# A graph-network kernel whose six VectorE loops are written out step by step

## The diff under test

`run_steps` takes a further argument, and the six calls for VectorE pass `loop=False`. VectorE's steps are then all written straight, with constants in place of semaphore targets worked out from a loop counter. Its operations, their order and their waits are the same. The programs of the other engines and the DMA queues keep their loops.

```diff
-def run_steps(eng, count, stages, unroll=SLOTS):
+def run_steps(eng, count, stages, unroll=SLOTS, loop=True):
...
-    if turns == 0:
+    if turns == 0 or not loop:
         for n in range(count + deepest):
             straight(n)
         return
...
             run_steps(v, NB, [(5, args_self), (2, compare), (5, args_both), (6, weigh_src), (5, top(0)), (6, weigh_dst), (5, top(1)), (6, weigh_one), (5, top(2)),
...
-                              (6, divided), (6, biased)], DEEP)
+                              (6, divided), (6, biased)], DEEP, loop=False)
...
-                              (6, total), (6, inverse), (6, divided), (6, biased), (6, residual)], DEEP)
+                              (6, total), (6, inverse), (6, divided), (6, biased), (6, residual)], DEEP, loop=False)
...
-                              (1, take_moments)], DEEP)
+                              (1, take_moments)], DEEP, loop=False)
...
-            run_steps(v, NG, [(2, scale), (5, add_ffn), (1, centre), (0, take)])
+            run_steps(v, NG, [(2, scale), (5, add_ffn), (1, centre), (0, take)], loop=False)
...
-            run_steps(v, NG, [(0, gated)])
+            run_steps(v, NG, [(0, gated)], loop=False)
...
-                run_steps(v, NG, [(2, normalise), (6, residual), (0, take_stats)], 2 * SLOTS)
+                run_steps(v, NG, [(2, normalise), (6, residual), (0, take_stats)], 2 * SLOTS, loop=False)
```

## What the kernel has to compute

```python
h = maximum(layernorm(x), 0)
loops: src, dst = edges + one self edge per node
def gatv2(x, W_l, W_r, att, bias):                 # twice, 4 heads of 32
    xl, xr = x @ W_l, x @ W_r
    e = einsum(leaky_relu(xl[src] + xr[dst], 0.2), att)
    ex = exp(e - segment_max(e, dst)[dst])
    return segment_sum(ex / segment_sum(ex, dst)[dst] * xl[src], dst) + bias
x = x + relu(gatv2(relu(gatv2(h, ...)), ...))
h = maximum(layernorm(x), 0)
# edge attention on h, original edges only
hn = layernorm(h, ln1);  Q, K, V = hn @ WQ.T, hn @ WK.T, hn @ WV.T
xi = relu(Q[dst] + K[src] + s_concat @ WS.T);  alpha = segment_softmax(xi @ w_a, dst)
z = segment_sum(alpha * (V[src] + xi @ WE.T), dst) * (1 + sigmoid(deg * w_g + b_g))
y = h + z
y2 = y + gelu(layernorm(y, ln2) @ ffn_w1.T + b1) @ ffn_w2.T + b2
s = sigmoid(relu(mean(y2, 0) @ se_w1.T + c1) @ se_w2.T + c2)
out = x + y2 * s
```

## Baseline

| what | value |
|---|---|
| device time, median of three | 6289.17 us |
| profiled execution: its time / its span | 6296.68 us / 6294.9 us |
| PE, DVE, ACT, POOL busy, whole span | 5222.4, 5191.7, 3432.4, 3334.7 us |
| 100 to 800 us (dense pass) | DMA share 0.98 to 0.99, DVE busy 632 of 700 us |
| 1400 to 1700 us (first attention layer) | PE busy 276.1, DVE 229.6 of 300 us, PEclk 0.94 |
| 3100 to 4000 us (edge attention) | ACT busy 846.0, DVE 768.4 of 900 us |
| 5000 to 5850 us (feed-forward) | PE busy 812.7, DVE 803.5 of 850 us, PEclk 1.00 |
| 5900 us to the end (final scaling) | DMA share 1.03, DVE busy 272.3 of 395 us |
| VectorE idle before L1718 in the feed-forward, "issue" | 17.6 us in 44 pieces |
| instruction queues q14 and q8 | 2.54 and 0.75 MB, 0.1% of the DMA engines each |

### One profiled run, no edit

One profiled execution on the slowest core, in us unless ns is written; L12 is line 12 of the kernel. 1 busy time (PEld: TensorE's weight loads), 2 busy tenths in 40 slices (PEclk: granted clock), 3 DMA queues, 4 the chain that ended last, 5 costly groups with the idle time before them and its releaser, 6 DMA issues. The chain is left out here.

```text
span 6294.9 us, 122405 instructions
## 1 busy us (share of the span) xinstructions
PE 5222.4 (83%) x24185; PEld 3430.6 (54%) x24185; DVE 5191.7 (82%) x22411; ACT 3432.4 (55%) x8453; POOL 3334.7 (53%) x3183
## 2 busy tenths in 40 slices
PE   4999979999996999999478888886999999999400
PEld 2555556666665888888356666663444444444200
DVE  5999957777775888888688888877999999999676
ACT  3666656666663333333199999993455544554200
POOL 1222277777772777777567777763444444444200
PEclk8999989999997888888688888898999999999755
DMA  6999966766663444444233333322222222222599
GB/s 208 357 363 359 366 187 215 214 207 208 207 210 105 144 144 142 142 143 145 78 83 89 89 89 88 88 71 88 95 95 98 97 95 95 98 97 95 218 402 392
DMA packets 781616, 1055.16 MB, mean 168 GB/s; under 512 B 230869, under 2 KB 387196, under 8 KB 781260
## 3 DMA queue, kind: packets, MB, share of 16 engines
q1 hardware_dynamic: 670956, 835.86, 39.5%
q0 software_dynamic: 82080, 164.62, 9.2%
q10 hardware_dynamic: 28224, 51.39, 2.1%
HBM read 494.48 MB, written 573.46 MB: 170 GB/s over the span
## 5 line engine op out<-in xcount | busy, mean ns | idle before, releaser
L1745 PE MATMUL f_pH<-f_hT,F1T 128*128 128x512 f32 x1568 | 706.4, 593 | 0.0
L1751 PE MATMUL f_pF<-f_GT,F2T 128*128 128x512 f32 x1568 | 705.4, 592 | 0.0
L1666 POOL TENSOR_TENSOR f_r<-f_vu,half 128x4 f32<-128x4 f32 x196 | 199.6, 1018 | 792.5 <-DVE f_vu L95 792.5
L507 ACT ACTIVATE g_signs<-g_pF,g_FB 128x392 f32<-128x392 f32 x784 | 454.0, 586 | 273.9 <-PE g_pF L469 269.9
L1778 ACT ACTIVATE f_GT<-f_pH,fb 128x512 f32<-128x512 f32 x784 | 538.8, 687 | 100.7 <-PE f_pH L1745 98.5
L225 POOL DMA_INDIRECT e_XX<-tab_x,e_IB x392 | 418.6, 1068 | 170.4 <-issue 130.5
L2293 POOL TENSOR_TENSOR rstd<-vpe,half 128x4 f32<-128x4 f32 x196 | 205.2, 1047 | 570.6 <-DVE vpe L95 570.6
L225 POOL DMA_INDIRECT g_XS<-tab_xx,g_IB x392 | 405.3, 1034 | 155.0 <-issue 121.9
L1270 POOL DMA_INDIRECT tab_z<-e_O,e_OB x392 | 406.8, 1038 | 149.5 <-issue 146.4
L849 POOL DMA_INDIRECT tab_x<-g_O,g_OB x392 | 405.1, 1034 | 144.7 <-issue 143.2
L225 POOL DMA_INDIRECT g_XD<-tab_xx,g_IB x392 | 411.6, 1050 | 124.0 <-issue 121.6
(11 more groups left out here) (476 smaller groups left out, 16109.0 us busy)
## 6 DMA issues: line engine op xcount, KB each, us to landing
tab_xx<-X SPq DMA_DIRECT2D x196, 512.0 KB, 4.7
tab_st<-g_ST SPq DMA_DIRECT2D x196, 272.0 KB, 3.1
X<-in_x SPq DMA_DIRECT2D x196, 256.0 KB, 4.6
tab_h<-H1N SPq DMA_DIRECT2D x196, 256.0 KB, 4.5
tab_x<-X SPq DMA_DIRECT2D x196, 256.0 KB, 4.7
tab_z<-g_zero SPq DMA_DIRECT2D x98, 512.0 KB
f_X<-tab_x SPq DMA_DIRECT2D x196, 256.0 KB, 2.7
f_Z<-tab_z SPq DMA_DIRECT2D x196, 256.0 KB, 2.9
```

The source lines that it names most:

```text
L507: act.activation(signs[:, i], pF[0:EP, 0:T], ACT.Sign, bias=FB[:, st.wslot, t, 2 + i:3 + i], scale=-1.0, accum_out=raw[:, st.slot, t, i:i ...
L1745: nc.tensor.matmul(pH[c][:, :], k.F1T[:, c], hT[:, st.slot % 2], start=True, stop=True).then_inc(up_done, 1)
L1751: last = nc.tensor.matmul(pF[:, :], k.F2T[:, c], GT[:, st.slot % 2, c], start=c == 0, stop=c == 3)
```

## Measured

Faster: a run takes 1.0% less time than it did.

The kernel takes 6230.57 us after the change (median of four runs, 6223.7 to 6235.27), against 6289.52 us for the kernel before in the same comparison: 59 us less. The measured ratio is 0.9898, with a 95% interval from 0.9887 to 0.9910; on 6290 us that is 64 us, about 1%. It is not the quotient of those two medians, which is 0.9906. The larger sets of runs of the kernel before that stand beside the experiments have medians of 6295.02 (17 runs) and 6294.25 us (13 runs), and 6230.57 us is 0.9898 and 0.9899 of these.

The account below looks back on a forecast made before the run. The prediction took VectorE's "issue" idle time, once per loop turn, as removable where TensorE, ScalarE or DMA did not set the pace: 42 + 4 + 17 + 10 - 3 = 70 us less, or 6219 us, range 6165 to 6265 us.

Parts of the forecast that it names:

- 42 us for the first attention layer: First attention layer: nine or ten loop turns, each losing 4.5 us of its gap, make about 42 us to gain.
- 4 for the second: Second attention layer: TensorE is busy throughout, so most of 24.9 us idle is slack; 4 us counted as gain.
- 17 for the edge attention: Edge attention: ScalarE is busy 94% of the time, so half of 35.1 us idle, 17 us, counted as gain.
- 10 for the feed-forward pass: Feed-forward pass: TensorE and VectorE both about 95% busy, so 10 us of 17.6 us idle counted as gain.
- less 3 for fetching: VectorE's straight code: fetched once for every step instead of once per loop, counted as a cost of 3 us.
- the visible idle time, 17.6 us: Feed-forward pass: VectorE idle time the trace puts down to "issue", once per loop turn, 17.6 us, taken as removable.
- The 4.5 us per turn: First attention layer: of one 4.86 us gap, 4.5 us are lost and only 0.4 us caught up.
- Counting half of the gaps: Edge attention: half of up to 35.1 us of VectorE's idle time at loop turns taken as gain, 17 us.
- Dense pass and final scaling: nothing forecast: Dense pass and final scaling: held by the DMA engines, shares of 0.98 and more, so no gain.
- The fear that fetching straight code through full DMA engines would hold VectorE up: Dense pass and final scaling: two stages of about 1200 us grow 10%, giving 6340 us; slower by over 0.2%: chance 0.08.

## Afterwards

### Why the prediction was right in sum and wrong in its terms

**The main cause.** The time came from the end of the backward jumps in VectorE's feed-forward loop. With that loop alone written straight the kernel took 6250.03 us against 6295.02 us, a ratio of 0.9931 (0.9915 to 0.9948): 43 of the 64 us for which the ratio of the whole change, 0.9898, stands. The second part is the first attention layer: with its loop alone written straight the kernel took 6275.67 us, a ratio of 0.9965 (0.9953 to 0.9978), 22 us. The product of the two ratios, 0.9896, leaves nothing for the other four stages.

**What was forecast.** 6219 us, between 6165 and 6265; measured 6230.57 us. The direction held, and so did the mechanism in its outline: idle time once per turn of a loop, named "issue", that straight code does not have. But of the terms of the sum, 42 us for the first attention layer, 4 for the second, 17 for the edge attention and 10 for the feed-forward pass, less 3 for fetching, one was far too small and two were too large.

**Feed-forward pass: 10 us forecast, 41 us in the traces.** The step that failed was to take the visible idle time, 17.6 us, as the most that could be won, and then a part of it. Two things were missed. First, VectorE has no slack in this pass: in the straight kernel, in 700 us of it, no idle time of VectorE of more than 0.15 us is left, and when GpSimd's add, which stretches VectorE's operations, was cut, the step fell from 7.94 to 7.75 us. Second, the delay of 0.4 us pushes VectorE's next operations into GpSimd's add of 1.3 us. The last of the four operations of L1718, which scale the rows, then took 1286 ns in place of 340. The operations of L1701, which in a straight step meet the end of that add, gave back only 0.64 us of it. Four steps took 32.72 us with a jump and 31.76 us without: 0.96 us per turn, more than twice what is listed as idle, and 42 us for 44 jumps. That it is the jump, and not the arithmetic on the loop counter, is shown by a loop of 16 steps in place of 4: its steps away from the jump carry the same arithmetic and took 7.99 us in the mean against 7.94 us straight.

That GpSimd's add is what stretches VectorE was shown by cutting it to 4 columns: the long forms were gone with all loops in place, and the kernel took a ratio of 0.9856 (0.9837 to 0.9876). In that kernel the jump still had its 0.40 us of idle time, but a turn took 31.0 us, no more than four straight steps. How the 0.96 us split into idle time, stretching and what is given back is read from single steps. The page "SBUF — State Buffer" of the Trainium skill says, in the section "SBUF: two separate sides", that VectorE in a 2-port mode and GpSimd lock a shared pair of ports for a whole instruction, and the other waits. The traces agree: the operation of 1286 ns began at 4825.86 us and ended at 4827.15 us, just after GpSimd's add at 4827.06 us. That the operation ran in such a mode is shown by no row here.

**First attention layer: 42 us forecast, 18 us in the stage and 22 us alone.** The 4.5 us per turn were read off three steps of 36.77 us with one gap, less three of 10.76 us. The failed step was to take 10.76 us as the pace of a straight step. The third of those steps, from 1534.57 to 1546.66 us, took 12.1 us, and from 1531.35 to 1538.17 us the granted clock was 0.5. The start of that step and busy times of TensorE and the others in this stretch, with the clock (0.50) third from the end:

```profile
1534.57 0.16 DVE L536 TENSOR_TENSOR g_MH<-g_MH 128x4 f32<-128x4 f32 x1
...
1531.40:1538.10 6.70, 6.70 (x24) 5.53 (x25) 4.77 (x15) 1.54 (x7) 5.18 (x6) 0.50 0.63 216
```

Straight code does not shed such steps: it has 29 steps of 12.4 us or so in 97, and a mean step of 11.28 us. A turn of eight steps took 92.3 us looped and 8 x 11.28 = 90.3 us straight, so a gap of nearly 5 us cost 2.0 us. Part of it was caught up, as the step behind it took 9.0 us; and turns with a gap held fewer of the other long steps. The layer scatters: with its loop kept and in the same place it took 1173.9 to 1184.4 us in four profiles, and straight 1166.2 and 1166.4 us in two.

And even those 2 us are not a price of the loop as such. With this loop kept and four other stages written straight, the same body of 457 instructions took 815.6 us for nine turns in place of 825.6 to 830.2 us, and the kernel a ratio of 0.9966 (0.9954 to 0.9979), although those four stages had next to nothing to give. With 64 small instructions put ahead of it, the nine turns took 843.0 us, and the kernel 1.0022 (1.0012 to 1.0031) of before. That the place of the body decides this is the reading that fits both; which places are good was not found: one packet of instructions in the gap came with 3.7 to 4.4 us of idle time (once 2.7 us) in the first of these kernels, and with 5.8 to 6.8 us, over two packets, in the other.

**Edge attention: 17 us forecast, none measured (1156.0 and 1156.1 us).** The forecast read ScalarE as busy 94% of the time, over a stretch that begins 30 us ahead of the stage. In 900 us within it ScalarE was busy 881.37 us before and 881.86 us after, 98% (the fourth busy time of each row; before, then after):

```profile
3200.00:4100.00 900.00, 747.52 (x4006) 546.10 (x4006) 784.20 (x4736) 881.37 (x2407) 674.49 (x637) 0.87 0.32 88
3175.00:4075.00 900.00, 742.86 (x4001) 541.50 (x4002) 782.12 (x4736) 881.86 (x2407) 683.26 (x637) 0.88 0.32 88
```

VectorE's idle time only went from "issue" into the wait for ScalarE's e_XX, 78.6 to 107.4 us. With the first attention layer alone written straight, the gaps at the jumps of this stage even grew from 29 to 49 us in all, and it took 1155.0 us. Counting half of the gaps had no row behind it. The second attention layer (4 us forecast, 1104.3 and 1104.9 us) was read rightly as TensorE's.

**Dense pass and final scaling: nothing forecast.** The final scaling took 381.5 and 382.6 us. The dense pass took 7 us less, but with its loop kept it took 760.5 to 763.6 us in five other profiles, so most of those 7 us are scatter of that stage. The fear that fetching straight code through full DMA engines would hold VectorE up did not come true, and neither is a fetch cost of 3 us to be seen. That cost rested on loop bodies being fetched once per loop, but behind each jump of the long loops packets of instructions land anew, and the instruction queue moved 2.54 MB before and 2.40 MB after.

**Why the sum held.** The feed-forward pass was 31 us too low, the dense pass 7 and the cost of fetching 3; the first attention layer was 20 to 24 us too high, the edge attention 17 and the second attention layer 5. The errors cancelled, by luck. The total is no sign that the terms were right.

### What to carry to other kernels

Ask of each stage which engine has no idle time left, over a stretch that lies wholly inside the stage. In this kernel a delay of VectorE counted for nothing where another engine was the busy one (20 us more of gaps in the edge attention changed no time), and where VectorE had no idle time it counted with all that it pushed. So compare the length of a turn with that of as many straight steps, not the sum of idle pieces. The straight steps at the head of a loop, taken over many steps, are that yardstick in the trace of before. In the first attention layer 15 of them took 11.22 us each in the mean, 89.7 us for eight, against 92.3 us for a turn. That makes 23 us for nine jumps, where 18 to 22 us were measured. Lengthening a loop body is no way out here: the bodies of 192 and 209 instructions left 0.4 us of idle time at a jump, those of 457 and more 2.5 us or more, and straight code left neither.

### What the runs showed of the hardware

- **The jump.** VectorE's loop bodies and the time from the branch to the next instruction of the sequencer, in the kernel before: 19 instructions 0.2 us, 192 and 209 instructions 0.3 us, 457 instructions 4.5 to 5.5 us, 523 and 802 instructions 2.8 to 3.7 us, and, in a kernel of its own, the feed-forward loop lengthened to 815 instructions 2.8 to 3.1 us. In other kernels the 457 instructions took 2.9 to 5.5 us. Behind every long one a packet or two of the instruction queue land; through the feed-forward loop of 209 instructions there is none at all. The page "Runtime: NRT & Kernel Launch" of the Trainium skill says, in "Instruction fetch mechanics", that the sequencer fetches ahead in order, and that a taken branch to a target that is no longer held has to wait for a DMA fetch. The traces agree. It gives blocks of 16 KiB, 256 instructions; here the packets of VectorE's instructions are of 8192 bytes, and in the straight feed-forward pass one came every 128 instructions in the mean, so the measurement says blocks of about 128.
- **Straight code was no larger to fetch in all.** The queue q14 moved 2.40 MB after the change and 2.54 MB before, as the long loops fetched parts of their bodies anew in each turn. The short feed-forward loop did not, and with it alone straight the queue moved 2.98 MB. VectorE also ran 26,324 instructions in place of 35,918, with the same 22,411 operations: gone are above all 9264 pieces of register arithmetic on loop counters.
- **The granted clock in the first attention layer.** It falls from 1.0 to 0.5 (2.4 to 1.2 GHz), mostly for 3.4 us at a time, 31 times in the straight layer. Each of the 29 long steps has such a stretch beside it. The busy times of two stretches of the kernel after, the second right behind the first:

```profile
1525.60:1528.90 3.30, 3.30 (x19) 3.16 (x18) 0.74 (x3) 1.54 (x7) 2.46 (x3) 0.63 0.67 224
1529.00:1540.00 11.00, 10.16 (x57) 7.18 (x56) 9.03 (x31) 7.42 (x26) 7.02 (x8) 1.00 0.62 201
```

  In the first the transposed products of L449 take 0.63 us a pair in place of 0.39 us. TensorE had stood idle for 0.84 us, waiting for ScalarE, up to 1521.88 us, 2.7 us before the clock fell; but it does so in nearly every step, also where the clock stays up. What would keep the clock up was not tried. If the low clock is what makes 29 steps 1.6 us longer, it is worth an estimated 46 us, not much less than this whole change.
